# Token stage of a language-model tower: one piece of the block weights' conversion moves from slot 10 to slot 14

### Which function is being tuned?

```python
def layer(enc, ws):                 # token stage: 4 layers, one head of 128
    wq, wk = ws
    q = enc @ wq
    k = enc @ wk
    sims = jnp.einsum('bqd,bkd->bqk', q, k) * scale
    sims = jnp.where(causal_mask[None, :, :], jnp.float32(-1000000000.0), sims)
    attn = jax.nn.softmax(sims, axis=-1)
    enc = jnp.einsum('bqk,bkd->bqd', attn, enc)
    return (enc, None)
...
h = _L0_tok_ref(x, L0_tok_Wq, L0_tok_Wk)
h = h + _L0_attn_ref(_layernorm(h, axis=-1), ...)   # 16 query heads of 32, 2 key heads
h = h + _L0_ffn_ref(_layernorm(h, axis=-1), ...)    # block: attention with 16 heads of 128, then 8 experts
```

### Which lines change?

The tuple that names the slots in which a block weights' piece is converted is changed. It is read by ScalarE's slot function (`if s in BLOCK: blk.upper(act, BLOCK.index(s))`) and by POOL's (`if s in BLOCK: blk.lower(pool, BLOCK.index(s))`).

```diff
-    BLOCK = (8, 9, 10, 11, 12, 13)
+    BLOCK = (8, 9, 11, 12, 13, 14)
```

### Where does the old version spend its time?

One profiled execution on the slowest core, in us unless ns is written; L12 is line 12 of the kernel. 1 busy time (PEld: TensorE's weight loads), 2 busy tenths in 40 slices (PEclk: granted clock), 3 DMA queues, 4 the chain that ended last, 5 costly groups with the idle time before them and its releaser, 6 DMA issues. The chain is left out here.

```text
span 396.0 us, 7525 instructions; the slowest of 8 cores (392.1 to 396.0 us)
## 1 busy us (share of the span) xinstructions
PE 370.0 (93%) x2540; PEld 317.7 (80%) x2540; DVE 251.5 (64%) x665; ACT 236.5 (60%) x579; POOL 188.3 (48%) x151
## 2 busy tenths in 40 slices
PE   8799989999799999998999987899999999999996
PEld 7688978888577787876778766798888888999995
DVE  4655646576737678976865688899887434353234
ACT  3767788632858687974343344898786516554410
POOL 2276999600377667501001242554332623988840
PEclk9999999999969999999999999999999999999999
DMA  6995000000820040001200003990003245955001
GB/s 174 256 325 170 0 2 0 2 0 2 247 74 1 2 94 0 5 0 41 105 2 0 3 0 95 281 238 7 2 0 113 64 145 150 321 170 161 0 2 53
DMA packets 24806, 32.72 MB, mean 83 GB/s; under 512 B 4672, under 2 KB 15040, under 8 KB 24640
## 3 DMA queue, kind: packets, MB, share of 16 engines
q1 hardware_dynamic: 24624, 31.98, 27.2%
q10 hardware_dynamic: 144, 0.26, 0.2%
HBM read 31.71 MB, written 0.52 MB: 81 GB/s over the span
## 5 line engine op out<-in xcount | busy, mean ns | idle before, releaser
L1603 POOL TENSOR_SCALAR ba_Pr<-ba_Pr,ba_rden 128x256 f32<-128x256 f32 (+1 forms) x32 | 26.9, 843 | 39.3 <-DVE ba_rden L1786 39.3
L894 DVE CUSTOM_DVE_ANT_0 at_Pr<-at_S_bank,all_mask 128x128 f32<-128x128 f32 (+3 forms) x64 | 30.1, 488 | 21.2 <-PE at_S_bank L733 20.9
L843 ACT ACTIVATE at_Pr<-at_Pr,at_least 128x128 f32<-128x128 f32 (+3 forms) x64 | 35.9, 562 | 3.0 <-DVE at_least L894 2.7
L227 POOL TENSOR_TENSOR tok_E_l<-all_H,tok_E_h 128x512 fp32r<-128x512 f32 x16 | 20.7, 1296 | 22.9 <-DVE all_H L434 12.3
L739 PE MATMUL at_T_bank<-all_ident,at_Pr 128*128 128x128 f32 x160 | 28.5, 279 | 0.9 <-DVE at_PT L900 0.4
L1083 POOL TENSOR_TENSOR bw_W_l<-bw_W_in,bw_W_h 128x1024 fp32r<-128x1024 f32 x12 | 28.8, 2398 | 0.5
L1899 POOL TENSOR_TENSOR bw_W_l<-bw_W_in,bw_W_h 128x2048 fp32r<-128x2048 f32 x4 | 18.4, 4611 | 20.1 <-ACT bw_W_h L1889 20.1
L1713 ACT ACTIVATE ba_Pr<-ba_Pr,ba_least 128x256 f32<-128x256 f32 (+1 forms) x32 | 19.7, 616 | 13.0 <-DVE ba_least L1773 12.7
L733 PE MATMUL at_S_bank<-at_K_s,at_Q_s 128*128 128x128 f32 (+3 forms) x64 | 24.0, 385 | 2.2 <-DVE at_least L894 2.0
L739 PEld LDWEIGHTS at_T_bank<-all_ident,at_Pr 128*128 128x128 f32 x160 | 20.0, 141 | 4.4 <-issue 1.4
L2133 DVE TENSOR_TENSOR ex_hidden<-ex_U_bank,ex_gate 128x512 f32<-128x512 f32 (+1 forms) x8 | 5.0, 625 | 27.3 <-PE ex_U_bank L102 27.2
(11 more groups left out here) (359 smaller groups left out, 1381.7 us busy)
## 6 DMA issues: line engine op xcount, KB each, us to landing
bw_W_in<-in_blk_w SPq DMA_DIRECT2D x6, 1024.0 KB, 10.7
bw_W_in<-in_blk_wo SPq DMA_DIRECT2D x8, 512.0 KB, 9.8
ew_W_in<-in_wg SPq DMA_DIRECT2D x4, 512.0 KB, 6.4
ew_W_in<-in_wu SPq DMA_DIRECT2D x4, 512.0 KB, 7.6
ew_Wd_in<-in_wd SPq DMA_DIRECT2D x4, 512.0 KB, 9.0
bw_W_in<-in_wg SPq DMA_DIRECT2D x4, 512.0 KB, 4.9
bw_W_in<-in_wu SPq DMA_DIRECT2D x4, 512.0 KB, 6.0
bw_W_in<-in_wd SPq DMA_DIRECT2D x4, 512.0 KB, 6.9
```

Source lines behind the costliest of these rows:

```text
L227: pool.tensor_tensor(E_l[level % 2][:, j], H[:, j], E_h[level % 2][:, j].bitcast(F32), ALU.subtract).then_inc(enc_lo, 1)
L843: act.activation(Pr[s % NP][:, 0:n], Pr[s % NP][:, 0:n], ACT.Exp, bias=least[:, one], scale=-1.0, accum_out=den[:, j % 2, h:h + 1])\
L894: dve.tensor_tensor_reduce(out=Pr[s % NP][:, 0:n], in0=S_bank[s % 2][:, 0:n], in1=mask[:, SEQ - n:SEQ], scale=-SCALE, scalar=-MASKED, op0= ...
L1603: pool.tensor_scalar(Pr[w % NP][:, 0:n], Pr[w % NP][:, 0:n], rden[:, one], 1.0, ALU.mult, ALU.mult).then_inc(p_norm, 1)
```

### How long did it take before?

| what | us |
|---|---|
| three runs | 396.34, 397.10, 397.33 (median 397.1) |
| the profiled execution, its own time | 397.75 |
| span of its slowest core (core 0) | 396.0 |
| spans of its other cores | 392.1 to 395.4 |
| TensorE (PE) busy on core 0 | 370.0, 93% of the span |
| DVE, ACT, POOL busy on core 0 | 251.5, 236.5, 188.3 |

### What did the forecast say?

TensorE's own work was taken to set the pace from 40 to 95 us, except at marked waits; ScalarE bound slot 11. Terms -0.95 + 0 + 0 + 0 took 397.1 to 396.15 us, range 395.0 to 397.4.

### What happened to the run time?

The kernel needs nearly the same time, 0.29% less.

The changed kernel took 396.06 us (median of 8 runs, 395.31 to 396.54) against 397.15 us (median of 8 runs of the kernel before, 396.34 to 397.36). The ratio is 0.9971, with a 95% interval of 0.9959 to 0.9983: 1.1 us less. A second set of runs of the same two kernels gave 0.9977 (0.9968 to 0.9986), 0.9 us less. The forecast, 0.95 us, is a ratio of 0.9976 and lies in both intervals. Both gains are under 0.3% of the time, and neither interval reaches 1. Three executions among the later runs (405.44, 406.94 and 407.04 us), in which the cores of one die show a granted clock of 0.94 to 0.96 and spans about 10 us longer, are left out of every median, mean and ratio.

The account below looks back on a forecast made before the run.

Parts of the forecast that it names:

- part 1: Without slot 10's third ScalarE copy, slot 11's 0.93 us wait for `rows` disappears, the 0.55 wait stays: 0.95 us gained.
- parts 2 and 4: Slots 11 to 13 keep their order, shifted 0.95 us at no cost; POOL catching up about 2.4 us gains nothing.
- part 3: Slot 14: the incoming copy fits ScalarE's idle times, 0.03 us to spare; cost 0, likeliest up to 0.2, at most 0.95.
- part 4: Slot 14: POOL's sixth subtraction, 2.4 us, is covered by 21.30 us of idle time and costs nothing.
- Rival B: End of slot 15: POOL's new subtraction blocks VectorE's centring; loss up to 2.4 us, 398.55 us; chance 0.03.
- The sum: Whole kernel, every core: -0.95 + 0 + 0 + 0 = -0.95 us, from 397.1 to 396.15 us.
- rival C: Attention stage, 110 to 118 us: clock decides; loss up to 3.0 us, chance 0.08, or gain 1.5, chance 0.06.

Follow-up runs that it names:

- The first run: The last block piece converted in slot 15 in place of 14, otherwise as the changed kernel: 397.00 us, ratio 1.0001 to the kernel before.

### Why was the prediction right, and where its reasons fell short?

**The mechanism and its size (part 1).** Right: the marked wait of 0.93 fell to nothing, the one of 0.55 stayed, and slot 12 starts 0.95 us earlier. Moving POOL's subtractions and no copy gave nothing; taking a copy from slot 11 instead gave 0.15 us at most.

**Slots 11 to 13 and POOL's catching up (parts 2 and 4).** Right: 18.97 us from slot 11's `turn` to slot 15's before and after, and nothing from POOL's subtractions alone.

**Where TensorE sets the pace.** The text says that wherever no idle time is marked, nothing that another engine does has an effect. That was too strong, and it did no harm here. Slot 12 had no marked idle time and gave up 0.15 us when slot 11's copy went, and `turn_rows` of slot 11 still hid 0.15 in the changed kernel.

**Slot 14's cover (part 3).** Right, and as narrow as it looked: one copy cost nothing, a second cost 0.93. In the changed kernel `ET_h` starts 75.40 - 75.11 = 0.29 us behind `rows`, not 0.26, so the 0.03 us to spare are there. With so narrow a margin, that nothing at all was given back was partly luck.

**POOL's cover in slot 14 (part 4).** The end was right, and the reason was too short. The text takes POOL's 21.30 us of idle time as the cover, "nine times over", and names the attention stage's `stack` as late next. The first run shows that the real cover was the 0.91 us up to VectorE's centring, and that this was late next. Rival B had the place, the mechanism and this room (0.9 us), and priced the loss at up to 2.4 us. One slot later it took place and cost 0.98: the centring lost 1.65, of which TensorE had some 0.7 to spare.

**The sum.** 0.95 was forecast for every core, and it is 0.95 between rows of one core. The two measured ratios amount to 1.1 and 0.9. That the first median came within 0.1 us of 396.15 is partly luck, as the two sets differ by 0.2. The first start of line 870 was forecast near 92.05 on core 0 and is at 91.8; that core already ran 0.25 us ahead at slot 7 (`turn` at 38.55 for 38.80), and the rest is the 0.95.

**The clock (rival C).** It did not make the result. In the second set the mean granted clock of all cores is 0.9967 for the changed kernel and 0.9964 for the one before, and the cores with a clock of 0.998 or more have a mean span of 392.01 us against 392.72, 0.7 less at the same clock. No run changed the clock by itself, so why some cores are held at 1.2 GHz for a few us near 110 and others aren't stays open.

### What carries over to other kernels?

Work that fills an engine's idle time is free only in the slots where that engine has the room. Add the start-to-start times of its instructions, slot by slot, and compare with what the bounding engine waits for: here one move of 0.95 us of copying was worth 0.95 us, while the same move from the slot beside it was worth 0.15 at most. Compare distances between two rows of one core, since the marked idle times can leave out a part of a loss. Look also at what other engines do at the new time: slot 15, with over 20 us of idle time on GpSimd around it, was still the wrong one, as a short VectorE operation that TensorE waits for stood in it.

### What did the runs show of the hardware?

A VectorE operation from SBUF to SBUF with one source (128 x 512, float32) took 0.49 us alone and 2.14 us when GpSimd's subtraction had started 0.53 us ahead of it; it ended 0.29 us after the subtraction. With the last 0.51 us of a subtraction in its way it took 0.80, and again ended 0.29 us after it. The subtraction that it met kept its length: 2.38 us, against 2.39 where they did not meet. I had given this meeting a chance of 0.03 in the changed kernel, and had not expected it to come as soon as the piece went one slot further.
